# Attention: the next head's nine Q, K and V transfers divided over five tiles, and the mask added four tiles ahead

**Trace summary.** How to read it: one execution, slowest core, us unless ns; L and a number is a source line. 1 busy time by engine, 2 the same in 40 slices (tenths; PEclk the granted TensorE clock), 3 DMA queues, 4 the chain that set the end, 5 groups by cost and what they waited for, 6 DMA issues and landing times. The chain is left out here.

```text
span 4629.3 us, 97547 instructions
## 1 busy us (share of the span) xinstructions
PE 4328.7 (94%) x34769; PEld 3246.9 (70%) x34769; DVE 2744.5 (59%) x7505; ACT 2682.1 (58%) x3823; POOL 2605.7 (56%) x2388
## 2 busy tenths in 40 slices
PE   7886999999999999999999996999999996999998
PEld 6765888888888888888888884555555552444443
DVE  5554878887888878887888785222222214554453
ACT  4444989998999989998999894111111111222221
POOL 5564989898888989898988884000000001222220
PEclk9998999999999999999999997999999997999999
DMA  5779787877778887878787774101111003000000
GB/s 206 250 234 311 253 267 257 272 252 265 250 271 267 295 278 254 273 248 273 252 272 255 269 251 147 28 18 27 27 27 27 9 9 141 19 27 18 27 18 18
DMA packets 267046, 794.69 MB, mean 172 GB/s; under 512 B 85921, under 2 KB 135601, under 8 KB 191281
## 3 DMA queue, kind: packets, MB, share of 16 engines
q1 hardware_dynamic: 265520, 776.55, 50.6%
q10 hardware_dynamic: 1152, 12.98, 0.7%
HBM read 698.87 MB, written 90.58 MB: 171 GB/s over the span
## 5 line engine op out<-in xcount | busy, mean ns | idle before, releaser
L688 DVE CUSTOM_DVE_ANT_0 b_scores<-b_s_bank,b_scores 128x512 f32<-128x512 f32 x2048 | 1410.9, 689 | 499.7 <-PE b_s_bank L855 415.5
L677 POOL TENSOR_TENSOR b_low<-b_probs 128x512 f16<-128x512 f32 x1536 | 1568.5, 1042 | 128.8 <-ACT b_probs L769 98.1
L769 ACT ACTIVATE b_probs<-b_t_bank 128x512 f32<-128x512 f32 x2048 | 1213.1, 593 | 240.5 <-PE b_t_bank L849 211.5
L762 ACT ACTIVATE b_scores<-b_scores,b_shift 128x1024 f32<-128x1024 f32 x1024 | 1168.9, 1142 | 20.2 <-DVE b_lifted L693 20.2
L849 PE MATMUL b_t_bank<-b_ident,b_scores 128*128 128x128 f32 x6144 | 1003.7, 272 | 0.0
L847 PE MATMUL b_s_bank<-b_kst,b_qst 128*128 128x512 f32 x2046 | 992.6, 485 | 11.0 <-DMA b_mask_add<-mask_add 6.1
L835 PE MATMUL b_o_bank<-b_vh,b_probs 128*128 128x99 bf16 x8192 | 891.7, 208 | 31.1 <-POOL b_low L677 31.0
L849 PEld LDWEIGHTS b_t_bank<-b_ident,b_scores 128*128 128x128 f32 x6144 | 796.1, 140 | 143.6 <-issue 0.9
L836 PE MATMUL b_o_bank<-b_vh,b_low 128*128 128x66 bf16 x8192 | 863.3, 194 | 0.0
L835 PEld LDWEIGHTS b_o_bank<-b_vh,b_probs 128*128 128x128 bf16 x8192 | 711.2, 98 | 39.0 <-POOL b_low L677 39.0
L668 POOL TENSOR_TENSOR b_scores<-b_scores,b_mask_add 128x512 f32<-128x512 f32 x512 | 596.9, 1166 | 173.9 <-DMA b_scores<-in_fside 153.4
(11 more groups left out here) (204 smaller groups left out, 4298.3 us busy)
## 6 DMA issues: line engine op xcount, KB each, us to landing
b_scores<-in_fside SPq DMA_DIRECT2D x512, 1024.0 KB, 5.6
b_qst<-q SPq DMA_DIRECT2D x128, 256.0 KB, 8.3
b_kst<-k SPq DMA_DIRECT2D x128, 256.0 KB, 8.9
q<-a_parts SPq DMA_DIRECT2D x32, 512.0 KB, 5.1
k<-a_parts SPq DMA_DIRECT2D x32, 512.0 KB, 9.8
v<-a_v_out ACTq DMA_DIRECT2D x8, 1584.0 KB, 5.2
b_vh<-v SPq DMA_DIRECT2D x32, 396.0 KB, 12.5
a_x_in<-in_x SPq DMA_DIRECT2D x8, 1024.0 KB, 5.8
```

Of the source, the lines that this page charges most:

```text
L677: pool.tensor_tensor(low[t % 2][:, c, :], probs[t % 2][:, c, :], top[t % 2][:, c, :], ALU.subtract).then_inc(pool_low, 1)
L688: dve.tensor_tensor_reduce(scores[w][:, cols], s_bank[c % SB][:, :], scores[w][:, cols], -1.0, 3.0e38, ALU.add, ALU.min, chunk_min[w % 2][ ...
L762: act.activation(scores[w][:, cols], scores[w][:, cols], ACT.Exp, bias=shift[w][:, 0:1], scale=-1.0).then_inc(exp_done, 1)
L769: act.activation(probs[w % 2][:, c, :], t_bank[c][:, :], ACT.Copy).then_inc(copied, 1)
```

**Old kernel.**

| what | value |
|---|---|
| median of 3 runs | 4631.6 us (4626.6 to 4636.22) |
| the profiled execution's own time | 4631.13 us |
| its span in the trace | 4629.3 us |
| busy, whole span: PE / ACT / DVE / POOL | 4328.7 / 2682.1 / 2744.5 / 2605.7 us |
| granted clock of TensorE, mean | 0.974 |
| queue of SyncE's transfers (q1) | 776.55 MB, 50.6% of the 16 DMA engines' span |
| a bias tile: transfers, size, issue to landing | 512, 1024 KB, 5.6 us |
| Q / K / V of a head: transfers, issue to landing | 128 / 128 / 32, 8.3 / 8.9 / 12.5 us |

**Task.**

```python
q = (x @ Wq + bq).reshape(B, S, N_HEAD, HEAD_DIM).transpose(0, 2, 1, 3)
k = (x @ Wk + bk).reshape(B, S, N_HEAD, HEAD_DIM).transpose(0, 2, 1, 3)
v = (x @ Wv + bv).reshape(B, S, N_HEAD, HEAD_DIM).transpose(0, 2, 1, 3)
scores = jnp.einsum('bhqd,bhkd->bhqk', q / math.sqrt(HEAD_DIM), k)
scores = scores + attention_bias
scores = jnp.where(src_mask, -jnp.inf, scores.astype(jnp.float32))
probs = jax.nn.softmax(scores, axis=-1).astype(v.dtype)
ctx = jnp.einsum('bhqk,bhkd->bhqd', probs, v)
```

**Change tried.** The nine transfers that SyncE issued at tile 1 of a head are issued at tiles 1, 3, 5 and 7 (a Q and a K transfer each) and 9 (V), each time after the bias tile of that step. The wait that keeps them from overwriting the head before stays at tile 1. GpSimd adds the mask four tiles ahead of the tile that it splits, where it was five.

```diff
-MASK_AHEAD = 5
+MASK_AHEAD = 4
+HEAD_AT = (1, 3, 5, 7, 9)
...
-        def load_head(queue, b, h, side):
-            row = b * H + h
-            for r in range(len(Q_PARTS)):
-                rows = slice(HD * r, HD * (r + 1))
+        def load_head(queue, b, h, side, r):
+
+            row, rows = b * H + h, slice(HD * r, HD * (r + 1))
+            if r < len(Q_PARTS):
                 queue.dma_start(qst[side][rows, :].bitcast(F32), q_rows[row, Q_PARTS[r]]).then_inc(head_loaded[side], 16)
                 queue.dma_start(kst[side][rows, :].bitcast(F32), k_rows[row, K_PARTS[r]]).then_inc(head_loaded[side], 16)
-            queue.dma_start(vh[side].rearrange("p (c s) v -> p c (s v)", s=NS), v_rows[b, h]
-                            ).then_inc(head_loaded[side], 16)
+            else:
+                queue.dma_start(vh[side].rearrange("p (c s) v -> p c (s v)", s=NS), v_rows[b, h]
+                                ).then_inc(head_loaded[side], 16)
...
-            load_head(sp, 0, 0, 0)
+            for r in range(len(Q_PARTS) + 1):
+                load_head(sp, 0, 0, 0, r)
...
-                    if q == 1 and not last:
-
-                        if not first:
-                            wait_apart(sp, pv_done, hd * PER_HEAD, sp_gate)
-                        load_head(sp, *((b + 1, 0) if batch_ends else (b, h + 1)), 1 - side)
+                    if q == 1 and not (first or last):
+                        wait_apart(sp, pv_done, hd * PER_HEAD, sp_gate)
+                    if q in HEAD_AT and not last:
+                        load_head(sp, *((b + 1, 0) if batch_ends else (b, h + 1)), 1 - side, HEAD_AT.index(q))
```

**Effect.** Run time went down by 0.83%.

| kernel | median | range | runs |
|---|---|---|---|
| before | 4631.83 us | 4626.6 to 4636.22 | 4 |
| after | 4592.95 us | 4591.22 to 4596.03 | 4 |

The ratio of after to before is 0.9917, with a 95% interval of 0.99 to 0.9934. The kernel is 38.9 us faster, where 29.7 us were forecast; the time lies just under the low end of the range (4593). The profiled execution after took 4591.22 us, with a span of 4589.4 us against 4629.3.

The account below looks back on a forecast made before the run. The prediction took TensorE to set the pace in attention, held up once a head by GpSimd's late split. It subtracted TensorE's 29.7 us wait from 4631.6 for 4601.9, say 4602 us, range 4593 to 4613.

Parts of the forecast that it names:

- Main cause: Once per attention head, nine transfers in SyncE's queue delay a bias tile; GpSimd waits 4.47 us, TensorE loses 0.82 us.
- Both act on the same delay, so they don't add: Divided head transfers (at most two ahead of a bias) and the later mask (4.61 us more) remove one same wait.
- Why 153 us of waiting were worth so little: GpSimd's 153.4 us of waiting in attention are off the path; only TensorE's 29.7 us wait for the split counts.
- The size of the lateness: Bias lateness in each head falls from over 4 us to below its new slack; 4.61 us exceeds the 4.47 us wait.
- The rival with VectorE waiting for a mask added later: In attention, 0.05 us on each of 512 tiles loses 26 us; 4645 us with transfer contention; unlikely, slower overall given 0.03.
- the sum: Whole kernel: 4631.6 us less TensorE's 29.7 us wait for the split in attention gives 4601.9, say 4602 us.
- up to 5 us: Of the head waits, up to 5 us may remain, or be gained on top where a wait delayed the step behind.
- the start: TensorE's idle time at the first mask stays; VectorE's waits for GpSimd, one of 34.8 us at the start, count nothing.

**Why the prediction was right in its mechanism and short in its size.**

**Main cause: right.** The prediction said that nine transfers in SyncE's queue make a bias tile late once in a head, that GpSimd, in order, then gives TensorE its split late, and that this is what the change removes. In the trace TensorE's wait for the split fell from 29.7 us in 28 times to 3.6 us in one, and the heads behind the first went from 75.0 to 74.0 us each. The kernel went from 4631.83 to 4592.95 us.

**"Both act on the same delay, so they don't add": right.** With only the transfers divided the kernel took 4599.56 us, with only the mask four tiles ahead 4597.64 us: each part alone brings some 31 to 33 of the 38.9 us, and together they bring 6.6 and 4.7 us more than either (the 4.7 us lie within the noise). They reach it by different ways. Divided transfers let the bias land after 7.1 us in place of 14.6; the later mask leaves it landing after 14.4 us and asks for it 4.61 us later, which is GpSimd's period per tile. That second run also shows what does not cost: for 10 us behind its burst the DMA engines were full, at 1.03 and 409 GB/s, and TensorE was busy for all 10.00. The Trainium skill, in "DMA: Bandwidth & Descriptors", section "Queues, rings and completion order", says that each DMA engine consumes a ring's descriptors in order. The landing times agree: a bias issued behind the nine transfers took 14.6 us, and the same one behind two of them 7.1.

**Why 153 us of waiting were worth so little: right, and now with its rule.** By the wait rows GpSimd is ahead of TensorE by 3.66 us, and only the part of its wait over that is lost. Waits of 6.33, 5.04 and 8.03 us in three kernels cost TensorE 2.66, 1.39 and 4.36 us. So moving V alone (396 of 2444 KB) two tiles later gave 4603.46 us, 27.1 us less, and loading V twice gave 4683.52 us, 53 us more.

**The size of the lateness: read too narrowly.** The prediction took one head's wait of 4.47 us for the size of all and set 4.61 us of later asking against it. The waits ran from 3.7 to 6.3 us, and the later mask alone left seven of them, of up to 2.0 us. They cost TensorE nothing because of the slack, which the prediction had only as one pair (4.47 us of GpSimd, 0.82 of TensorE) and did not work out.

**The rival with VectorE waiting for a mask added later: it did not occur.** The mask of a tile was finished 11.2 us before VectorE read it in the kernel before and 6.6 us in the kernel after (medians of the 512 tiles; at the least 7.7 and 5.8 us behind the first twenty). The move took 4.6 us out of a reserve that had them. No wait of VectorE for a mask is left behind the start. The 4645 us of this rival do not follow from its terms: 26 us on 4602 give 4628, and no run shows the other 17.

**The failed step: the sum.** The prediction put the gain equal to TensorE's wait rows, 29.7 us, with "up to 5 us" for what a wait delays behind it. The rows' term itself measured 26.1 us, since they hold the start's wait of 5.2 us, of which 3.6 stayed. Attention became 35.9 us shorter, so 9.8 us were not in these rows. The sum held no term for what follows:

- The clock was granted at half for two stretches of attention before and for none after, once TensorE was past its start. One lies behind a stall of 2.66 us in head 9, the other at the start, behind the first split. The windows of the kernel before and, below, of the kernel after (stretch, length, busy us of PE, PEld, DVE, ACT, POOL, clock, DMA share, GB/s):

```profile
424.60:431.50 6.90, 5.59 (x39) 4.84 (x40) 1.60 (x7) 1.66 (x3) 6.90 (x8) 0.51 1.06 395
1115.00:1127.70 12.70, 10.04 (x125) 8.83 (x124) 8.23 (x28) 10.44 (x15) 5.96 (x7) 1.00 1.02 348
1127.80:1131.20 3.40, 3.40 (x20) 2.85 (x19) 1.62 (x7) 0.60 (x1) 3.40 (x4) 0.50 0.74 247
```

```profile
416.20:431.50 15.30, 11.62 (x121) 9.67 (x120) 8.62 (x30) 10.77 (x16) 8.89 (x9) 1.00 1.06 379
1115.00:1127.70 12.70, 12.70 (x156) 11.33 (x155) 10.29 (x34) 11.81 (x17) 11.58 (x12) 1.00 0.94 287
1127.80:1131.20 3.40, 3.40 (x44) 3.02 (x43) 2.63 (x11) 3.07 (x5) 3.06 (x4) 1.00 0.72 255
```

  In equal stretches of 3.4 us TensorE started 20 matmuls at half clock and 44 at full. Head 9 took 78.25 us before and 73.79 after, 4.5 us, of which its wait row explains 2.66; half of 3.4 us explains 1.7 more. The two stretches are 10.2 us long, 1.3 us of it still inside the stall at the start, so they are worth up to 4.4 us. The level there is the lower of two, 1.2 and 2.4 GHz. The Trainium skill, in "TensorE: Matmul & The Clock Gate", section "Terms", puts the penalty at the time spent at the low ratio times one minus the ratio, which is the half used here; head 9 agrees.
- A stall costs TensorE more than its idle row says. The lines show the scoring matmuls around the wait of 0.82 us in the kernel before:

```profile
1500.48 0.50 PE L847 MATMUL b_s_bank<-b_kst,b_qst 128*128 128x512 f32 x1
...
1501.64 0.48 PE L847 MATMUL b_s_bank<-b_kst,b_qst 128*128 128x512 f32 x1
...
1503.26 0.22 PE L835 MATMUL b_o_bank<-b_vh,b_probs 128*128 128x99 bf16 x1 [0.82 <-POOL b_low L677]
...
1503.77 0.48 PE L847 MATMUL b_s_bank<-b_kst,b_qst 128*128 128x512 f32 x1
```

  The steps between their starts are 1.16 and 2.13 us, so the wait cost 0.97. The lengths of the heads agree: each of heads 1 to 30 but head 9 was longer before than after by its wait row and 0.16 to 0.27 us more, also the three heads that have no row. These are 5.8 us over thirty heads, with 0.2 us taken for head 9; the other 1.6 us of head 9 are the clock's. With 26.1 us of waits and up to 4.4 us of clock that makes up to 36.3 us, against 35.9 measured. The Trainium skill, in "Perfetto Trace Analysis", section "Tensor Engine Instruction", says that TensorE's end is estimated from the instruction's size, while its start is reported as the beginning of its data prefetch. The trace agrees that the row is too short a measure: 0.82 us idle, 0.97 us by starts.
- About 4 us lie behind attention, where the code is the same. That part took 1807.6 us before, 1803.7 after, 1803.3 with only the transfers divided and 1807.3 with only the mask moved. With V at tile 3 it took 1807.4 us and with V loaded twice 1806.3. The clock was at half there for 154.3 us before and 146.8 after, which would be worth up to 3.8 us, but with V loaded twice it was 156.3 us and the time was shorter than before. Executions of the kernel before alone lie up to 14.6 us apart (4624.25 to 4638.87), so these 4 us may be no effect of the change. No run isolates them, and their cause stays open.

**Also short: the start.** The prediction left the start as it was. In the kernel before GpSimd adds two masks (2.26 us) ahead of its first split, after a wait for the mask's load, and with the mask four tiles ahead only one (1.15 us):

```profile
422.60 2.26 POOL L668 TENSOR_TENSOR b_scores<-b_scores,b_mask_add 128x512 f32<-128x512 f32 x2 [11.54 <-DMA b_mask_add<-mask_add]
```

```profile
422.61 1.15 POOL L670 TENSOR_TENSOR b_scores<-b_scores,b_mask_add 128x512 f32<-128x512 f32 x1 [11.50 <-DMA b_mask_add<-mask_add]
```

TensorE's first wait went from 5.2 to 3.6 us, and head 0 from 87.24 to 83.34 us with the clock stretch above. With only the mask moved head 0 took 84.97 us and the half-clock stretch behind its first split was 3.4 us long; with only the transfers divided they were 87.08 and 6.8 us, and the stretch was 6.8 us in the kernel before too.

**What to carry to other kernels.**

Where an in-order helper engine waits for a late transfer, subtract its slack over the engine that sets the pace first, and count only the rest; past the slack every us counts in full, and more where the clock falls behind the stall. A burst of transfers that aren't urgent can be divided so that the urgent ones pass, or its first user can be asked later in its order: either brought most of the gain here (31 to 33 of 38.9 us), so try the one-constant edit first. For the price of TensorE's stalls read the steps between matmul starts and the granted clock right behind the stall, not only the wait rows.

**What was unexpected of the hardware.**

- Full DMA engines did not slow TensorE, VectorE or ScalarE. With only the mask moved, so with all nine transfers still in one burst, the thirty heads took 2219.8 us, as in the kernel after (2219.3). At a share of 1.03 and 409 GB/s the busy times of 10 us were 10.00, 8.31 and 9.25 us, as in the quieter window of the kernel after (10.00, 8.51 and 9.26 at 0.80).
- Short stalls cost clock. With V loaded twice TensorE's stalls in the thirty heads were 1.1 to 4.4 us long and 14 stretches at half clock came with them, each begun inside or right behind a stall of 1.9 us or more; four other stalls of 2.1 to 2.3 us had none. The 39 us of added waits came with 53 us of added time in the medians.
